# Statistics folded into the last pair, single-pass logits and biases, and a weight split moved from GpSimd to VectorE

### What is the reference?

```
x = x + attn(layernorm(x));  x = x + xattn(layernorm(x), ctx)
xf     = layernorm(x).reshape(2048, 256)
logits = einsum('td,ed->te', xf, gate_w)              # 8 experts
top_w, top_i = top_k(logits, 2);  top_w = softmax(top_w)
gates  = zeros(2048, 8);  gates[t, top_i] = top_w
y      = einsum('td,edo->eto', xf, expert_w) + expert_b[:, None, :]
x      = x + einsum('te,eto->to', gates, y)
```

### What does the change do?

The cross attention's last pair adds its output straight into x_all and makes its statistics there, without GpSimd's copy; the other 15 pairs' moments and deviations are made earlier, and the last deviation is made in the experts' block. In that block the table load of ScalarE is gone; the second pair of expert weights is split by VectorE in place of GpSimd. Logits are made of three float32r products (high by high, high by low, low by high) in place of one float32 product, and wait for the inputs' low parts. A bias is one float32r product over 24 rows (gates high, high, low; biases high or low to match) in place of a float32 product over 8. The gate transposes move from behind unit 2 to behind unit 3, the biases from behind unit 4 to behind unit 5.

```diff
--- before.py
+++ after.py
@@ -1498,7 +1498,7 @@
                     pool.wait_ge(S["pc_early_x"], done(b))
                     if not isinstance(b, int) or (b + 1) // QUADS + 1 < PAIRS:
                         keep_ctx(pair, buf)
-                    if live == LIVE:
+                    if live == LIVE and left > 1:
                         pool.wait_ge(pair_stats, b // QUADS + 1)
                         pool.tensor_copy(x_all[:, b // QUADS, :], x_new[buf_of(u)][:]).then_inc(pair_kept, 1)
                         pool.tensor_copy(stats_all[:, b // QUADS, :], stats[buf_of(u)][:]).then_inc(pair_kept, 1)
@@ -1801,9 +1801,9 @@
 
             run_units(body, act, before)
             act.wait_ge(pair_moments, 1)
-            act.activation(lnv[:], moments[:, :, 1], ACT.Ln, bias=eps[:]).then_inc(lnv_done, 1)
+            act.activation(lnv[:, 0:PAIRS - 1], moments[:, 0:PAIRS - 1, 1], ACT.Ln, bias=eps[:]).then_inc(lnv_done, 1)
             act.wait_ge(lnv_done, 1)
-            act.activation(rstd[:], lnv[:], ACT.Exp, scale=-0.5)
+            act.activation(rstd[:, 0:PAIRS - 1], lnv[:, 0:PAIRS - 1], ACT.Exp, scale=-0.5)
 
         @block.vector
         def _(dve):
@@ -1917,7 +1917,21 @@
 
             def body_of_pairs(b, u, live=LIVE, left=LIVE):
                 body(b, u, live, left)
-                if live == LIVE and u % QUADS == QUADS - 1:
+                if left == 2:
+                    dve.wait_ge(pair_kept, 2 * (PAIRS - 1))
+                    for p in range(PAIRS - 1):
+                        last = dve.bn_aggr(moments[:, p, :], stats_all[:, p, :])
+                    last.then_inc(pair_moments, 1)
+                if left == 1:
+                    last = PAIRS - 1
+                    dve.wait_ge(S["wo_x"], done(b))
+                    dve.wait_ge(pair_kept, 2 * last)
+                    dve.tensor_tensor(x_all[:, last, :], x_all[:, last, :], outacc[:], ALU.add).then_inc(pair_out, 1)
+                    dve.wait_ge(pair_out, last + 2)
+                    dve.bn_stats(stats_all[:, last, :], x_all[:, last, :]).then_inc(pair_stats, 1)
+                    dve.wait_ge(pair_stats, PAIRS)
+                    dve.bn_aggr(moments[:, last, :], stats_all[:, last, :])
+                elif live == LIVE and u % QUADS == QUADS - 1:
                     dve.wait_ge(S["wo_x"], done(b))
                     dve.wait_ge(pair_kept, 2 * (b // QUADS))
                     pair, buf = b // QUADS, buf_of(u)
@@ -1927,10 +1941,6 @@
                     dve.bn_stats(stats[buf][:], x_new[buf][:]).then_inc(pair_stats, 1)
 
             run_units(body_of_pairs, dve, before)
-            dve.wait_ge(pair_kept, 2 * PAIRS)
-            for p in range(PAIRS):
-                last = dve.bn_aggr(moments[:, p, :], stats_all[:, p, :])
-            last.then_inc(pair_moments, 1)
 
 
 def experts_block(nc, sems, x_all, moments, rstd, gate_w, experts, expert_b, lower, ident, loaded, loaded_count,
@@ -1965,7 +1975,12 @@
         Z = sb("Z", [P, NP])
         rZ = sb("rZ", [P, NP])
         gates = [sb(f"gates{i}", [P, NP, E]) for i in range(2)]
-        gatesT = sb("gatesT", [E, G])
+        gates_high = sb("gates_high", [P, NP, E], F32R)
+        gates_parts = sb("gates_parts", [P, NP, 3, E])
+        gatesT = sb("gatesT", [3 * E, G], F32R)
+        gate_high, gate_low = (sb(n, [P, KH, E], F32R) for n in ("gate_high", "gate_low"))
+        bias_parts = sb("bias_parts", [3 * E, HID], F32R)
+        lnv_last, eps = sb("lnv_last", [P, 1]), sb("eps", [P, 1])
         y = [psum(f"y{i}", [P, 2, HID]) for i in range(RING)]
         turned = [psum(f"turned{k}", [P, G]) for k in range(KH)]
         small = psum("small", [P, G])
@@ -1980,6 +1995,8 @@
         gatesT_x, gatesT_s, bias_x, biased, y_x, y_s = (
             sem(n) for n in "gatesT_x gatesT_s bias_x biased y_x y_s".split())
         stored = sem("stored")
+        gate_high_s, gate_low_s, bias_high_s, bias_low_s, gates_high_s, gates_parts_s, gates_low_s, eps_s, lnv_s, rstd_s = (
+            sem(n) for n in "gate_high_s gate_low_s bias_high_s bias_low_s gates_high_s gates_parts_s gates_low_s eps_s lnv_s rstd_s".split())
         block = ctx.enter_context(nc.Block())
 
         def over(t, n):
@@ -1999,7 +2016,8 @@
 
         @block.gpsimd
         def _(pool):
-            for ep in range(1, EP):
+            pool.memset(eps[:], EPS).then_inc(eps_s, 1)
+            for ep in range(2, EP):
                 pool.wait_ge(w_high_s, ep + 1)
                 pool.tensor_tensor(w_low[ep][:], chunk(ep), w_high[ep][:], ALU.subtract).then_inc(w_low_s, 1)
             for g in range(1, GROUPS):
@@ -2023,27 +2041,34 @@
                 last.then_inc(turned_x, 1)
 
             def logit_products(g):
-                pe.wait_ge(xg_s, KH * (g + 1))
+                pe.wait_ge(x_low_s, KH * (g + 1))
+                if g == 0:
+                    pe.wait_ge(gate_low_s, 1)
                 if g >= 1:
                     pe.wait_ge(gatesT_s, g)
                 for p in range(NP):
+                    at = slice(p * P, (p + 1) * P)
                     for k in range(KH):
-                        last = pe.matmul(small[:, p * E:(p + 1) * E], xg[g % 2][:, k, p * P:(p + 1) * P], gate_w[:, k, :],
-                                         start=(k == 0), stop=(k == KH - 1))
+                        for i, (inputs, weights) in enumerate(((x_high, gate_high), (x_high, gate_low), (x_low, gate_high))):
+                            last = pe.matmul(small[:, p * E:(p + 1) * E], inputs[g % 2][:, k, at], weights[:, k, :],
+                                             start=(k + i == 0), stop=(k == KH - 1 and i == 2))
                 last.then_inc(logit_x, 1)
 
             def turn_gates(g):
-                pe.wait_ge(gates_s, g + 1)
-                for p in range(NP):
-                    last = pe.transpose(small[0:E, p * P:(p + 1) * P], gates[g % 2][:, p, :], ident)
+                pe.wait_ge(gates_parts_s, g + 1)
+                pe.wait_ge(gates_low_s, g + 1)
+                for p in range(NP):
+                    last = pe.transpose(small[0:3 * E, p * P:(p + 1) * P], gates_parts[:, p, :, :].rearrange("p a e -> p (a e)"), ident)
                 last.then_inc(gatesT_x, 1)
 
             def bias_products(g):
                 pe.wait_ge(gatesT_s, g + 1)
+                if g == 0:
+                    pe.wait_ge(bias_low_s, 1)
                 if g >= 1:
                     pe.wait_ge(biased, 2 * g)
                 for p in range(NP):
-                    last = pe.matmul(bias[p // 2][:, p % 2, :], gatesT[:, p * P:(p + 1) * P], expert_b[:],
+                    last = pe.matmul(bias[p // 2][:, p % 2, :], gatesT[:, p * P:(p + 1) * P], bias_parts[:],
                                      start=True, stop=True)
                 last.then_inc(bias_x, 1)
 
@@ -2054,10 +2079,10 @@
                 if u == 0:
                     pe.wait_ge(x_low_s, KH * (g + 1))
                 if g == 0 and p == 0:
-                    if ep == 0:
-                        pe.wait_ge(w_low0_s, 1)
+                    if ep < 2:
+                        pe.wait_ge(w_low0_s, ep + 1)
                     else:
-                        pe.wait_ge(w_low_s, ep)
+                        pe.wait_ge(w_low_s, ep - 1)
                 if n >= RING:
                     pe.wait_ge(y_s, 2 * (n + 1 - RING))
                 for k in range(KH):
@@ -2072,9 +2097,9 @@
             for g in range(GROUPS):
                 for u in range(UNITS_Y):
                     expert_pair(g, u)
-                    if u == 2:
+                    if u == 3:
                         turn_gates(g)
-                    if u == 4:
+                    if u == 5:
                         bias_products(g)
                     if u == 5 and g + 1 < GROUPS:
                         turn(g + 1)
@@ -2107,17 +2132,37 @@
                 act.wait_ge(gatesT_x, g + 1)
                 if g >= 1:
                     act.wait_ge(bias_x, g)
-                act.copy(gatesT[:], small[0:E, :]).then_inc(gatesT_s, 1)
-
-            act.preload_act_table_set("natural_log_exp_and_others")
+                act.copy(gatesT[:], small[0:3 * E, :]).then_inc(gatesT_s, 1)
+
+            def split_gates(g):
+                act.wait_ge(gates_s, g + 1)
+                if g >= 1:
+                    act.wait_ge(gates_low_s, g)
+                    act.wait_ge(gatesT_x, g)
+                act.copy(gates_high[:], gates[g % 2][:]).then_inc(gates_high_s, 1)
+                act.wait_ge(gates_high_s, g + 1)
+                act.copy(gates_parts[:, :, 0:2, :], gates_high[:].unsqueeze(2).broadcast_to([P, NP, 2, E])).then_inc(gates_parts_s, 1)
+
+            def deviation_of_last():
+                act.wait_ge(eps_s, 1)
+                act.activation(lnv_last[:], moments[:, PAIRS - 1, 1:2], ACT.Ln, bias=eps[:]).then_inc(lnv_s, 1)
+                act.wait_ge(lnv_s, 1)
+                act.activation(rstd[:, PAIRS - 1:PAIRS], lnv_last[:], ACT.Exp, scale=-0.5).then_inc(rstd_s, 1)
+
```

(29 more changed lines are left out.)

### What does the profiler show before the change?

How to read it: one execution, slowest core, us unless ns; L and a number is a source line. 1 busy time by engine, 2 the same in 40 slices (tenths; PEclk the granted TensorE clock), 3 DMA queues, 4 the chain that set the end, 5 groups by cost and what they waited for, 6 DMA issues and landing times. The chain is left out here.

```text
span 1670.6 us, 39531 instructions
## 1 busy us (share of the span) xinstructions
PE 1570.3 (94%) x13863; PEld 1286.6 (77%) x13867; DVE 1374.0 (82%) x2430; ACT 1224.0 (73%) x3993; POOL 717.4 (43%) x1083
## 2 busy tenths in 40 slices
PE   5889999999999999999999998479999999998898
PEld 3668888878888878888888887358888888886787
DVE  4769999989999999999999998367777767775776
ACT  2669999989999989999999998266666666664210
POOL 3246666666666666666666665230101111000210
PEclk8899999999999999999999999599999999999899
DMA  3001111111111101111111100330000000000000
GB/s 145 33 26 39 48 48 48 33 47 48 35 44 48 48 32 48 48 48 42 38 48 48 48 32 17 121 108 2 0 0 0 0 0 0 0 1 1 10 16 26
DMA packets 18076, 59.32 MB, mean 36 GB/s; under 512 B 2152, under 2 KB 8432, under 8 KB 17776
## 3 DMA queue, kind: packets, MB, share of 16 engines
q1 hardware_dynamic: 18032, 58.76, 10.6%
HBM read 56.66 MB, written 2.10 MB: 35 GB/s over the span
## 5 line engine op out<-in xcount | busy, mean ns | idle before, releaser
L500 PE MATMUL bank<-x_high,w_high 128*128 (+1 forms) x512 | 227.8, 445 | 11.5 <-POOL w_low L345 11.2
L500 PE MATMUL bank<-x_high,w_low 128*128 (+1 forms) x512 | 203.6, 398 | 0.0
L500 PE MATMUL bank<-x_low,w_high 128*128 (+1 forms) x512 | 202.6, 396 | 0.0
L345 POOL TENSOR_TENSOR w_low<-head_weights,w_high 128x1024 fp32r<-128x1024 f32 x64 | 153.5, 2398 | 5.1
L355 POOL CAST o_high<-o_chan 128x512 fp32r<-128x512 f32 x64 | 39.1, 612 | 243.8 <-DVE o_chan L901 243.8
L867 DVE SCALAR_TENSOR_TENSOR k_chan<-bank,head_weights,k_chan 128x504 f32<-128x504 f32 (+2 forms) x192 | 140.0, 729 | 4.0 <-ACT k_chan L696 1.6
L867 DVE SCALAR_TENSOR_TENSOR w_chan<-bank,head_weights,w_chan 128x504 f32<-128x504 f32 (+2 forms) x192 | 139.3, 725 | 4.0 <-ACT w_chan L696 4.0
L867 DVE SCALAR_TENSOR_TENSOR q_chan<-bank,head_weights,q_chan 128x504 f32<-128x504 f32 (+2 forms) x192 | 139.4, 726 | 1.3 <-ACT q_chan L696 1.3
L867 DVE SCALAR_TENSOR_TENSOR v_chan<-bank,head_weights,v_chan 128x504 f32<-128x504 f32 (+2 forms) x192 | 138.4, 721 | 0.1
L500 PEld LDWEIGHTS bank<-x_high,w_high 128*128 128x128 f32 x512 | 98.2, 192 | 27.0 <-issue 13.5
L1776 ACT CAST x_pc_high<-x_bank 128x256 fp32r<-128x256 f32 x64 | 23.9, 373 | 126.0 <-PE x_bank L1657 126.0
(11 more groups left out here) (246 smaller groups left out, 5359.8 us busy)
## 6 DMA issues: line engine op xcount, KB each, us to landing
head_weights<-in_w_heads SPq DMA_DIRECT2D x64, 648.5 KB, 3.9
experts<-in_xWkq SPq DMA_DIRECT2D x4, 768.0 KB, 5.7
x_raw_vo<-in_xWvo SPq DMA_DIRECT2D x4, 768.0 KB, 7.8
x_all<-in_x SPq DMA_DIRECT2D x4, 512.0 KB, 8.7
Wo<-in_Wo SPq DMA_DIRECT2D x1, 2048.0 KB, 11.5
experts<-in_experts SPq DMA_DIRECT2D x1, 2048.0 KB
out<-x_all SPq DMA_DIRECT2D x16, 128.0 KB, 1.7
ctx_all<-in_ctx SPq DMA_DIRECT2D x1, 768.0 KB, 8.5
```

The source lines that it names most:

```text
L345: pool.tensor_tensor(w_low[par][:], hw[par][:, 0:W_F2], w_high[par][:], ALU.subtract).then_inc(S["w_low_s"], 1)
L500: last = pe.matmul(bank[:], weights[par][:, cols], inputs[:, turn, kk, :], start=(kk + i == 0), stop=(kk == KH - 1 and i == 2))
```

### What were the times without the change?

| | before |
|---|---|
| time, median of 3 runs | 1675.52 us (1671.47 to 1676.33) |
| profiled execution: its own time / its span | 1672.37 us / 1670.6 us |
| TensorE matmul busy | 1570.3 us, 94% |
| VectorE busy | 1374.0 us, 82% |
| ScalarE busy | 1224.0 us, 73% |
| GpSimd busy | 717.4 us, 43% |
| TensorE busy, 1530 to 1545 us | 8.06 of 15.00 us, clock 0.89 of full |
| TensorE busy, 1545 to 1550 us | 2.89 of 5.00 us, clock 0.53 |
| TensorE busy, 1550 to 1562 us | 8.97 of 12.00 us, clock 0.77 |
| TensorE busy, 1590.4 to 1617.5 us (one group) | 27.10 of 27.10 us, clock 1.00 |

### What was predicted before the run?

TensorE was taken to bound the kernel. Handover -2.2, biases -5.8 and logits +2.5 sum to -5.5 us, with the start netting nothing and perhaps 1 us from the clock: 1669.0 us, range 1662.5 to 1673.5.

### Did it help?

Change in run time: -0.28%.

| | before | after |
|---|---|---|
| time, median of 20 runs each | 1676.25 us (1671.47 to 1679.12) | 1671.16 us (1667.93 to 1678.82) |
| ratio | | 0.9972, 95% interval 0.9962 to 0.9982 |
| profiled execution: own time / span | 1672.37 / 1670.6 us | 1672.12 / 1670.3 us |
| TensorE matmul busy | 1570.3 us | 1572.9 us |
| GpSimd busy | 717.4 us | 713.1 us |

The kernel is faster by 5.1 us by the medians, 0.28% by the ratio (3.0 to 6.4 us). The two profiled spans hide it: that of before is among its fastest executions. The part that the change touches has to be measured from a mark inside the trace. I take VectorE's add of the cross attention's last output and the end of the last expert add, and call what lies between *the stretch*: 1541.68 to 1665.96 us before, 124.28 us; 1546.74 to 1665.37 us after, 118.63 us. It became 5.65 us shorter.

The account below looks back on a forecast made before the run.

Parts of the forecast that it names:

- The handover: From the last pair's statistics to the first normalisation: one aggregation stays on the path, so about 2.2 us go.
- The logits: Steady groups: three logit steps rise from 1.68 to 2.5 us each, 2.5 us lost.
- The biases: Steady groups: each bias step falls from 1.92 to about 0.47 us, saving 1.45 us in each of 4 groups, 5.8 us.
- Logits that cost more in a single pass: With 8 columns, weight loading sets the price: 24 products replace 16 records, taking 5.3 us instead of 3.60 at the start.
- The start: Expert stage's start: later, longer logits, repaid by VectorE's shorter gate chain; about 0.5 us gained, given back by moved gate transposes.
- A clock that stays up with less idling: TensorE's clock in the expert stage: less idling keeps it up, perhaps 1 us gained.
- The feared way to the other side: Each group's logits wait for GpSimd's low part, slack about 1 us; 3 us over in three groups ends at 1677 us.

### Why was the prediction right in its sum, and where steps were not?

**The main cause.** The gain of 5.1 us (ratio 0.9972, interval 0.9962 to 0.9982) is the single-pass biases and the shorter handover, less what the single-pass logits cost. From the last output of the cross attention to the last expert add, 124.28 us became 118.63 us, and 118.64 us in a second profile of the same kernel. Of that, four bias steps gave 1.92 - 0.66 = 1.26 us each, 5.04 us: with the biases alone put back to float32 the same stretch grew by just that, once 3.20 us lost to a half clock in two of its steps are taken off. The handover gave 3.71 - 1.42 = 2.29 us; with the old handover put back alone, the stretch without clock drops grew by 1.6 us, as the clock rose earlier and the first four units took 7.02 in place of 8.29 us. The logits took back some 2.7 us in three steps among the units and more at the start: with float32 logits the stretch was 4.85 us shorter. One by one these come to 5.04 + 1.6 - 4.85 = 1.8 us; the other 3.8 us lie in the rebuilt start and in how these parts act on one another there; its dropped table load and the later transposes and biases were not put back by themselves.

**The sum.** The prediction was 1669.0 us in 1662.5 to 1673.5; measured: 1671.16 us. The handover (2.2 us) and the logits (2.5 us) came as computed: 2.29 and 2.67 us. That the sum came out as near as it did is in part luck, as misses partly cancel: the biases gave 0.76 us less than the 5.8 us expected, the 1 us from a better clock did not show, and the start with the rest of the groups, taken as nothing net, gave 1.43 - 0.44 = 1.0 us.

**The biases: right in kind, too large.** A step was to fall to 0.47 us, by the spacing of long rows of 512-column products; it takes 0.66 us. In the trace the products do start 0.12 us apart, a quarter of 0.47 us, but only among the last three: the second starts 0.22 us behind the first, and the next step 0.21 us behind the fourth. So the missing 0.19 us is where TensorE turns to the biases and away from them, in each of the four groups, which a long row, having no such turns, could not show.

**Logits that cost more in a single pass: right.** The step said that with 8 columns to stream the price of a product is its weight load, so 24 loads cost more than 16 float32 records. 2.58 us / 24 is 0.107 us at full clock, 5.28 / 24 is 0.22 us at half; a float32 record costs 1.68 / 16 = 0.105 us. That a product costs what a record does is shown; that the load is what costs fits, and was not tested apart. The Trainium skill, "TensorE: Matmul & The Clock Gate", section "LDWEIGHTS (loading the stationary operand)", puts a load at P / 1.2 ns for P columns, by which 128 columns take about 107 ns, an estimate; the trace agrees at full clock and shows twice as much at half. With float32 logits put back alone, all else changed, the kernel took 1667.5 us, 0.9944 of before: the single-pass logits cost the change nearly half of what it could have had.

**The start: size too small, reason wrong.** The prediction expected about 0.5 us, given back by the moved gate transposes, because the tie steps, slow beside GpSimd's weight splits, would be freed by the split that moves to VectorE. The gate chain did shrink, from 8.06 us (logits copied at 1552.67, first expert add at 1560.73) to 3.35 us, and the start with the rest of the groups gave 1.43 us before the 0.44 us of the transposes. But with that split put back on GpSimd, in a single run, the chain stayed at 3.35 us; and with early float32 logits, the split on VectorE, it was 6.71 us (1555.70 to 1562.41), with a tie step of 2.62 us. What freed the chain is that the logits come so late that GpSimd is all but done (its splits end at 1558.76 us, the logits are copied at 1558.38 us). Behind such late logits the move of the split was worth nothing that this run can show; whether the fall from 8.06 to 6.71 us with early logits is its doing was not tested. The Trainium skill, "SBUF — State Buffer", section "Who interferes with whom", says that a VectorE instruction with two SBUF inputs and a GpSimd instruction that reads SBUF exclude each other for a whole instruction. The trace agrees: such steps of 256 elements take 0.41 or 0.42 us alone and 2.55 or 2.62 us beside splits of about 2.5 to 2.9 us.

**A clock that stays up with less idling: not so at the start.** TensorE did nothing from 1546.70 to 1548.16 us and was busy for 1.32 of the next 4.90 us, at a clock of 0.72. It ran without a gap from 1553.06 us on, and its clock stayed at half through all logits, 0.50, and at 0.66 over the first four units, 8.29 us instead of the 5.47 us that four units take at full clock. By the clock of these stretches the time at half came to about 13.7 us, and to 13.5 us at the start of the kernel before (estimates), so the change gained nothing there.

**The feared way to the other side** was that logits wait for GpSimd's low part of the next inputs, with 1 us of slack. In the changed kernel that part is ready at 1575.73 us and the logits start at 1576.98 us, 1.25 us later, and 1.2 us later in the other two groups:

```profile
1573.19 2.54 POOL L2028 TENSOR_TENSOR e_x_low<-e_xg,e_x_high 128x512 fp32r<-128x512 f32 x2 [14.43 <-ACT e_x_high L2123]
```

With the logits begun one unit (1.37 us) earlier, in four pieces, that wait appears in the chain; the kernel takes 1673.6 us against 1672.3 us, though the intervals overlap. The slack was read rightly. The time named for that case was not: 3 us in three groups on 1669.0 us make 1678 us and not 1677 us.

**What stays open.** With the old handover put back alone the kernel took 1676.15 us, about 4 to 5 us more than the changed kernel, of which the undisturbed stretch accounts for 1.6; with float32 biases alone it took 1680.2 us, some 3.5 us above what its stretch without clock drops accounts for. The profiles of both hold 3.2 us of loss to a half clock among the units, behind single-pass logits. Two profiles of the changed kernel hold none there, but 5 of its 27 executions ran at a mean clock of 0.966 or less and took 1673.63 to 1678.82 us. At so low a clock ran 6 of 12 with float32 biases and 5 of 10 with the old handover, but none of 12 with the logits in four pieces, of 6 with float32 logits and of 41 of the kernel before. That points to single-pass logits in one piece; it does not show it, as spreading them gave back no time.

### What carries over to other kernels?

Count the weight loads before splitting a float32 product into three single-pass ones: with 256 columns to stream it paid (1.92 to 0.66 us, here as one product over 24 stacked rows), with 8 it cost half as much again (1.68 to 2.58 us). Count too what it costs an engine to turn to a short step and back, here 0.19 us. When two engines exclude each other, ask when they meet, not only how much each has: a later start of one freed the chain here (8.06 to 3.35 us), and putting the moved work back left it at 3.35 us. Anchor a comparison of two traces at an event inside, since the executions' own totals can hide a difference of 5 us.

### What did the runs show of the hardware?

The granted clock fell to half within groups where TensorE had no gap: with float32 biases ten units took 15.33 and 15.35 us in place of 13.74 us (0.53 over the first 3.65 us of the first), and with the split back on GpSimd 16.55 us (0.50 over the first 4.30 us). That costs 1.6 us at a time or 3.2 us in one piece, and in these two profiles and in that with the old handover the loss came to 3.2 us in all.

The clock also differed far from the change, there with TensorE idle for part of the time. The first lines below are of the kernel before, the second of the changed kernel, at the start of the cross attention, where both issue the same work, the second 2 us later (windows view: start:end, us, then busy time and instructions of PE, PEld, DVE, ACT and POOL, PEclk, DMA share, GB/s):

```profile
1104.00:1108.00 4.00, 2.84 (x17) 2.28 (x16) 0.52 (x3) 2.34 (x9) 0.00 (x0) 1.00 0.39 161
1108.00:1112.00 4.00, 3.58 (x48) 2.66 (x48) 1.81 (x3) 2.89 (x17) 0.00 (x0) 1.00 0.00 2
```

```profile
1104.00:1108.00 4.00, 3.38 (x15) 2.53 (x13) 2.67 (x6) 1.17 (x2) 0.69 (x2) 0.50 0.50 155
1108.00:1112.00 4.00, 2.84 (x8) 2.02 (x7) 0.00 (x0) 1.88 (x9) 0.00 (x0) 0.50 0.10 41
```

Between two copies of context rows by GpSimd there, 38.23 us pass before (1102.28 to 1140.51) and 41.27 us after (1104.33 to 1145.60). That is 3 of the 5.06 us by which the changed kernel reached the last output of the cross attention later; the other 2 us had arisen ahead. The profile with the old handover shows 38.4 us, the five others with the new one 41.1 to 41.4 us; the instructions there are the same, and I have no cause for it. If it belongs to the new handover, that takes back more than its 2.29 us; the times speak against this, as the old handover put back alone took 4 to 5 us more.
